# Adapter stage of a fused convolution and adapter kernel: each tile's low part computed by VectorE from PSUM instead of by GpSimd from SBUF

### What is the reference?

```python
def reference(x, length, adapter_ids, log_dt, C, log_A_real, A_imag, D, weight):
    # x: (128, 64, 1024); weight: (16, 1024, 1024); all float32
    K  = kernel_of(log_dt, C, log_A_real, A_imag)           # (64, 1024) filters
    y  = causal_convolution(x, K) + x * D[:, None]          # by FFT in the reference
    x  = x + y * (arange(1024) < length[:, None])[:, None]  # filter stage
    w  = weight[adapter_ids]                                # one of 16 matrices per batch row
    return x + einsum('bsi,boi->bso', x, w)                 # adapter stage
```

### What does the change do?

The low part of a tile moves from GpSimd to VectorE. The transpose of a tile goes to one of the two buffers of `turned_ps` in PSUM, which the filter stage used, instead of to the single SBUF buffer `plain`; ScalarE and VectorE read it there. In VectorE's loop over tiles, the work for tile t is now: the pieces of a matrix that are due, the transpose of tile t+2, then the subtraction for tile t+1. The transpose no longer waits for the low part of tile t+1.

```diff
-            def tile_rest(t, s):            # GpSimd
-                pool.wait_ge(tile_high, t + 1)
-                high, low = (u_split[s][:, i, :, :].rearrange("p c b -> p (c b)") for i in range(2))
-                nc.gpsimd.tensor_tensor(low, plain[:, :], high, ALU.subtract).then_inc(tile_low, 1)
-            (and GpSimd's loops over the tiles)
...
-                    nc.scalar.copy(u_split[s][:, 0, :, :].rearrange("p c b -> p (c b)"), plain[:, :]
+                    nc.scalar.copy(u_split[s][:, 0, :, :].rearrange("p c b -> p (c b)"), turned_ps[:, s, :]
...
                 dve.wait_ge(tile_loaded[s], (pair + 1) * 32)
-                if not isinstance(t, int) or t:
-                    dve.wait_ge(tile_low, t)
-                V.transpose(plain[:, :].rearrange("p (c o r) -> p o c r", c=CH, r=32),
+                if not isinstance(t, int):
+                    dve.wait_ge(tile_low, t - 1)
+                V.transpose(turned_ps[:, s, :].rearrange("p (c o r) -> p o c r", c=CH, r=32),
                             xn[s][:, :].rearrange("p (o r c) -> p o c r", c=CH, r=32)).then_inc(tile_turned, 1)
+
+            def rest_low(t, s):             # VectorE
+                dve.wait_ge(tile_high, t + 1)
+                high, low = (u_split[s][:, i, :, :].rearrange("p c b -> p (c b)") for i in range(2))
+                V.tensor_tensor(low, turned_ps[:, s, :], high, ALU.subtract).then_inc(tile_low, 1)
...
             tile_turn(0, 1, 1)
+            rest_low(0, 0)
...
                     make_pieces(t, load_step(t))
                     tile_turn(pair + 1, t + BUFS, s)
+                    rest_low(t + 1, 1 - s)
(and the same in the loop over the last tiles)
```

More of the change, by code:

```diff
@@ L374, in _ @@
             decay_rates(PARTS[1])
-            def tile_rest(t, s):
-                pool.wait_ge(tile_high, t + 1)
-                high, low = (u_split[s][:, i, :, :].rearrange("p c b -> p (c b)") for i in range(2))
-                nc.gpsimd.tensor_tensor(low, plain[:, :], high, ALU.subtract).then_inc(tile_low, 1)
[L382 to L394, removed]
         @block.scalar
@@ L1020, in _ @@
                                     tile_turn(pair + 1, t + BUFS, s)
+                                with dve.If(dve.snap(step // (ON * 2), min_val=0, max_val=2)):
+                                    rest_low(t + 1, 1 - s)
         @block.tensor
```

### Where does the old version spend its time?

How to read it: one execution, slowest core, us unless ns; L and a number is a source line. 1 busy time by engine, 2 the same in 40 slices (tenths; PEclk the granted TensorE clock), 3 DMA queues, 4 the chain that set the end, 5 groups by cost and what they waited for, 6 DMA issues and landing times.

```text
span 1253.0 us, 22188 instructions
## 1 busy us (share of the span) xinstructions
PE 1188.6 (95%) x6284; PEld 1045.9 (83%) x6285; DVE 966.2 (77%) x715; ACT 295.4 (24%) x302; POOL 182.2 (15%) x101
## 2 busy tenths in 40 slices
PE   1799999999999987999999999999999998999996
PEld 1799999999999985888888888888887887888885
DVE  7687848778876558999959898855969949959950
ACT  2343432323333311111111111111111120121120
POOL 2000000000000002222122222222221220222220
PEclk9999999999999997999999999999999999999998
DMA  6477777989999846688857798583766767685832
GB/s 171 154 213 242 235 228 243 284 276 279 273 275 271 281 148 155 159 197 204 184 136 183 177 214 185 145 200 99 182 162 159 169 167 159 161 198 131 196 76 45
DMA packets 154840, 238.60 MB, mean 190 GB/s; under 512 B 14114, under 2 KB 112546, under 8 KB 154786
## 3 DMA queue, kind: packets, MB, share of 16 engines
q1 hardware_dynamic: 90882, 134.61, 41.9%
q10 hardware_dynamic: 63904, 103.31, 29.5%
HBM read 170.46 MB, written 70.03 MB: 192 GB/s over the span
## 4 chain that ended last, share of the span: by engine, by line
issue 75%; PE 15%; POOL 6%; DVE 2%; DVEq 0%; POOLq 0%; DMA 0%; SPq 0%; ACT 0%
PE prod_ps L1164 15%; POOL u_split L380 5%; DVE wt L865 0%; DVE wt L869 0%; DVE turned L860 0%; DMA c_sb<-in_L_cond_C_dram 0%; POOLq L382 0%; POOL big L368 0%; DVE exps L596 0%; DVE small L596 0%; DVE exps L588 0%; DVEq L995 0%; ACT res L514 0%; DVE raw L858 0%; POOL big L367 0%
## 5 line engine op out<-in xcount | busy, mean ns | idle before, releaser
L1164 PE MATMUL prod_ps<-wt,u_split 128*128 x3312 | 756.4, 391 | 19.0 <-ACT u_split L507 14.6
L1164 PEld LDWEIGHTS prod_ps<-wt,u_split 128*128 128x128 f32 x3312 | 624.5, 189 | 150.5 <-issue 20.7
L1089 PE MATMUL prod_ps<-t_split,u_split 128*128 128x400 f32 (+7 forms) x2304 | 376.2, 320 | 2.6 <-ACT t_split L437 1.4
L1089 PEld LDWEIGHTS prod_ps<-t_split,u_split 128*128 128x128 f32 x2304 | 362.8, 190 | 12.4 <-DVE u_split L759 1.7
L380 POOL TENSOR_TENSOR u_split<-plain,u_split 128x1024 fp32r<-128x1024 f32 x69 | 173.2, 2510 | 1021.6 <-ACT u_split L507 1021.6
L860 DVE STREAM_TRANSPOSE turned<-raw 128x2048 f32<-128x2048 f32 x64 | 265.8, 4153 | 2.2
L959 DVE STREAM_TRANSPOSE plain<-xn 128x1024 f32<-128x1024 f32 x69 | 147.1, 2133 | 112.3 <-POOL u_split L380 111.8
L514 ACT COPY res<-prod_ps 128x1024 f32<-128x1024 f32 x69 | 70.1, 1016 | 538.3 <-PE prod_ps L1164 395.8
L869 DVE TENSOR_TENSOR wt<-turned,wt 128x2048 f32 (+1 forms) x64 | 161.8, 2527 | 8.7 <-DVE wt L865 2.4
L838 DVE COPY_PREDICATED x_in<-live,prod_ps 128x912 f32<-128x912 uint8 x64 | 77.0, 1203 | 53.1 <-PE prod_ps L1089 53.0
L759 DVE TENSOR_TENSOR u_split<-turned_ps,u_split 128x1024 fp32r<-128x1024 f32 x64 | 78.2, 1221 | 47.5 <-ACT u_split L443 47.5
(11 more groups left out here) (159 smaller groups left out, 114.7 us busy)
## 6 DMA issues: line engine op xcount, KB each, us to landing
raw<-in_L_cond_weight_dram SPq DMA_DIRECT2D x256, 256.0 KB, 5.4
xn<-x_dram ACTq DMA_DIRECT2D x138, 256.0 KB, 3.8
out_dram<-res ACTq DMA_DIRECT2D x138, 256.0 KB
x_in<-in_x_dram SPq DMA_DIRECT2D x64, 512.0 KB, 4.9
strip<-kpad_dram SPq DMA_DIRECT2D x64, 512.0 KB, 6.1
x_dram<-x_in ACTq DMA_DIRECT2D x64, 512.0 KB, 6.3
kpad_dram<-kmat SPq DMA_DIRECT2D x3, 64.0 KB, 3.5
kpad_dram<-kmat SPq DMA_DIRECT2D x2, 32.0 KB, 1.7
```

The source lines that it names most:

```text
L1089: ins = T.matmul(acc[:, lo:hi], u[:, lhs, m, :], t[:, rhs, lo - P * m:hi - P * m], start=(m == 0 and (lhs, rhs) == (0, 0)), stop=(P * m + ...
L1164: ins = T.matmul(prod_ps[:, s, HALF * half:HALF * half + HALF], u_split[s][:, lhs, c, :], wt[:, bass.ds(at_buf + at_w, HALF)], start=(c == ...
```

### How long did it take before?

| What | Value |
|---|---|
| median of 3 runs | 1253.47 us |
| profiled execution, its own time | 1255.51 us |
| its span | 1253.0 us |
| granted TensorE clock, mean | 0.99 |
| busy: PE, DVE, ACT, POOL | 1188.6, 966.2, 295.4, 182.2 us |
| 680 to 800 us, busy: PE, DVE, POOL | 120.00, 108.40, 28.80 us |
| 960 to 1100 us, busy: PE, DVE, POOL | 134.10, 119.56, 29.95 us |

### What happened to the run time?

Run time went up by 1.7%.

| What | Before | After |
|---|---|---|
| median of 4 runs | 1253.27 us (1252.49 to 1255.73) | 1274.76 us (1272.53 to 1277.15) |
| ratio, 95% interval | | 1.0171 (1.0158 to 1.0183) |
| span of the profiled execution | 1253.0 us | 1275.2 us |
| granted TensorE clock, mean | 0.99 | 0.979 |
| busy: PE, DVE, ACT, POOL | 1188.6, 966.2, 295.4, 182.2 us | 1195.0, 1015.0, 291.9, 9.0 us |

A forecast was written before the change was run, and what follows sets the result against it. The prediction took TensorE as the adapter stage's limit, with VectorE next to it. Its terms, 7 + 3 + 23 - 6 = 27 us, less a little for slack at the stage's start, gave 1277 us, range 1262 to 1291 us.

The forecast's parts named there:

- VectorE's load: Adapter stage: the added subtraction takes VectorE from 43.6 to some 46 us per four tiles, costing 7 us at the stage's start.
- Nothing to win from GpSimd: Adapter stage: GpSimd's 2.5 us subtraction is hidden behind a nearly gapless TensorE, so removing it frees nothing on the path.
- slack: At the adapter stage's start: spare time that takes a little off the 27 us sum.
- The later stretches: Later runs of four-tile matrices in the adapter stage: VectorE's added work costs 3 us there.
- What comes back: VectorE, about once per matrix: a subtraction takes 2.29 instead of 4.44 us without GpSimd, plus a few tenths on a cast.
- The two-tile matrices: Two matrices: low part queued behind 18 us of VectorE work; TensorE waits about 9 us, then 2.5 us lateness; 23 us.
- further lateness: After each two-tile matrix's wait for the low part: about 2.5 us more lost on TensorE.
- Old waits: TensorE's earlier waits, 3.77 us at the two-tile matrices and some 3 us elsewhere, mostly go: minus 6 us.
- The way to the other side: PSUM transposes take half of 2.12 us, low parts come in time, old waits go: 1247 us; chance of faster 0.07.

### Why the forecast of 1277 us held, and which terms of it were off

**The main cause is the low part's place in VectorE's program order.** The subtraction that makes a tile's low part moved from GpSimd to VectorE, which also makes the next matrix in four pieces while TensorE multiplies the present one's tiles. The forecast said that the low part of tile t+1 stands behind all pieces due in tile t, and that at each of the two matrices with only two tiles TensorE would wait about 9 us for it. In the trace it waits 8.65 and 8.85 us there. That this is order and not load was shown from both sides. With GpSimd doing the subtraction, but only behind VectorE's work for the tile, the kernel took 1273.28 us, against 1251.09 us for the same kernel without that hold: 22.2 us from the later place, with VectorE's load unchanged. With VectorE doing all the new subtractions, but TensorE not waiting for them (it read the high part again in their place), it took 1255.81 us against 1252.64 us for the kernel before in that comparison: some 3 us from load. (The two come to more than the 21.5 us of the change; the held subtraction took 2.56 us on GpSimd, where VectorE's takes 1.20.)

**Nothing to win from GpSimd: right.** The forecast said that GpSimd's 2.5 us subtraction was hidden behind TensorE. TensorE had no wait in the stage for it before.

**VectorE's load: right in kind, too large.** The forecast put VectorE's work for a matrix of four tiles at some 46 us, from 43.6, and 7 us of lost time on the run of such matrices at the stage's start, less a little for slack there: 3.5 us, the difference between its sum of 27 us and the 23.5 us in its 1277 us. A matrix of four tiles measured 45.33 us (transposes at 536.18 and 581.51), and TensorE's waits up to 631 us are 0.38 and 1.05 us. So 3.5 us were left for a stretch that cost 1.4. The mis-sized term is the slack: TensorE ran from 480.51 to 584.39 us without a wait, so the low part was early for longer than the forecast allowed. The later stretches, put at 3 us, measured 2.3 (1.05, 1.07, 0.21).

**What comes back: right in kind, wrong in its parts.** The forecast counted on every matrix one VectorE subtraction slowed by GpSimd, 2.15 us, and a few tenths of a us on a cast. In the kernel before, VectorE made 14 matrices' pieces in the stage; 7 of the subtractions took 4.4 us instead of 2.29, some 15 us in all, and ten casts took 1.5 to 3.4 us instead of 1.2, some 12 us in all. So the subtraction came half as often as thought and the casts gave much more. The sum, 27 us, is 1.9 us per matrix, against the 2.4 or so that the forecast set against its 4.9 us of new work per four tiles. This pair of the kernel before, GpSimd's subtraction and a piece's on VectorE, shows it:

```profile
962.64 2.39 POOL L380 TENSOR_TENSOR u_split<-plain,u_split 128x1024 fp32r<-128x1024 f32 x1 [17.64 <-ACT u_split L507]
962.75 4.43 DVE L869 TENSOR_TENSOR wt<-turned,wt 128x2048 f32 x1 [0.16 <-DVE wt L865]
```

GpSimd ends at 965.03, VectorE 2.15 us later, which is nearly the 2.29 us that its instruction takes alone: it was held, not slowed in part. With GpSimd silent its mean is 2293 ns instead of 2527. The Trainium skill, "SBUF — State Buffer", section "Who interferes with whom", says that a VectorE instruction with two SBUF inputs contends with a GpSimd instruction that reads SBUF, and that the later one is blocked for the other's whole length; this pair agrees.

**The two-tile matrices: right in sum, with one part wrong.** The forecast put them at 23 us: two waits of 9 us and, behind each, 2.5 us of further lateness. The waits came (8.65 and 8.85 us), the further lateness, 5 us in all, did not. In its place came a cost that the forecast had left out, a lower clock. The windows behind the two long waits (busy us and instructions of PE, PEld, DVE, ACT, POOL, then the granted clock, DMA share and GB/s):

```profile
968.00:975.00 7.00, 7.00 (x21) 5.57 (x22) 6.81 (x5) 0.00 (x0) 0.00 (x0) 0.64 0.66 160
...
1078.00:1085.00 7.00, 6.92 (x22) 5.54 (x23) 6.84 (x6) 0.00 (x0) 0.00 (x0) 0.70 0.78 180
```

The forecast also miscounted what fills those 18 us of VectorE's work: one piece, and two transposes for the matrix behind it, not two pieces; its length was read rightly.

**Old waits: right.** The forecast took off 6 us for waits that TensorE had before, mostly for pieces. Of these 6.5 us, 0.84 us of waits for pieces are left, so 5.7 us went.

**The way to the other side did not open.** The forecast's strongest case for a faster kernel needed transposes into PSUM in half the time. They took 2130 ns, against 2133 into SBUF.

So 23.5 us was forecast (27 less 3.5 for slack), and 21.5 measured. By the two profiles it is 1.43 + 2.33 + 17.50 - 5.68 = 15.58 us of waits, 4.5 us of matmuls and 1.8 us of a later start. The two long waits and the old ones were forecast well. That the whole came within 2 us is luck in part: the lateness that did not come (5 us) is about as large as what the matmuls cost more (4.5 us) and the forecast left out, and the later start is in none of its terms.

### What carries over to other kernels?

When a short operation moves to another engine, ask what stands ahead of it there in program order at the moment somebody wants its result, in the worst tile and not on average: here 1.2 us of work stood behind 18 us of a matrix's pieces, the last 10 us of them for a matrix not wanted yet, and TensorE waited 8.65 us. Test it from both sides: the same delay on the old engine, and the same work on the new one with nobody waiting. Moving the operation forward is not free either, since an in-order engine then waits for that operation's own inputs (82.3 us of VectorE's time here).

### What was not expected of the hardware?

Adding a 1.23 us subtraction per tile to VectorE, while GpSimd kept its own, cost 120 us (1373.0 against 1253.0 us), and the instruction slowed most often was a small one: an addition of 128x256 that takes 0.46 us alone waited 1.01 us and then took 1.54 us when GpSimd's subtraction had just begun. The two engines fell into step: in 69 tiles VectorE lost time in this way ahead of that addition 36 times and ahead of the pieces' cast 14 times. The 128x2048 transposes showed none of it (4085 ns in that run, 4153 ns in the kernel before). This is again the rule of "Who interferes with whom" in the Trainium skill's "SBUF — State Buffer", and the trace agrees: the addition reads two tensors in SBUF, the transpose one. The cast reads one tensor too and was held all the same: at 607.86 us it took 2.87 us instead of 1.2, after 0.46 us of waiting, beside a GpSimd subtraction that had begun at 607.28. So in this trace two inputs are not the only case.
